# Two steps of the cross attention placed between the last tiles of the feed-forward before it

### What is the reference?

```python
x = x + tanh(g_xattn[0]) * L0_xattn(layernorm(x), ctx, ...)
x = x + tanh(g_ffn[0])   * L0_ffn(layernorm(x), ...)        # relu(x w1 + b1) w2, two experts and a shared one
x = x + tanh(g_xattn[1]) * L1_xattn(layernorm(x), ctx, mask, ...)
x = x + tanh(g_ffn[1])   * L1_ffn(layernorm(x), ...)        # the expert mixture

def L1_xattn(x, context, mask, ...):
    xn, cn = ln(x, ln1_s, ln1_b), ln(context, lnc_s, lnc_b)
    q = heads(xn @ Wq);  k, v = heads(cn @ Wkv)             # 16 heads of 64
    k, v = concat(null_k, k), concat(null_v, v)             # the null key comes first
    sim = where(mask, (q * 16 ** -0.5) @ k.T, -max)
    out = softmax(sim) @ v
    return ln(merge(out) @ Wo, lno_s, lno_b)
```

### What does the change do?

Steps 0 and 1 (`AHEAD = 2`) leave the loop of steps. The transposes of the first group's normalised rows come one tile earlier (u = 18), query 0 behind up tile 20, the null scores behind 21, scores 0 behind 22, query 1 behind 23; the first key product and scores 1 come ahead of down tile 21, the second key product ahead of down tile 22, and query 2 behind the last down tile. From u = 18 on the up products alternate between banks 4 and 6, since banks 0 to 3 and 5 go to the scores and queries. The probabilities of even steps go to the place of `ctx`, as those of `hraw` are still in use. The second group's output with its statistics, and its scaling, move on VectorE into step 2. The functions `scores` to `moe_bias` of TensorE and `query_out` to `high_part` of ScalarE are defined earlier with their text unchanged, apart from two lines in `probabilities`; "..." marks where they are cut.

```diff
--- before.py
+++ after.py
@@ -30,14 +30,15 @@
 
 
 
+AHEAD = 2
 ROWS_1, NULL_1 = 3, 5
 UNITS = {**{k: [("k", k)] for k in range(6)}, **{k: [("v", k - 6)] for k in range(6, 13)},
          13: [("k", 6), ("v", 7)], 14: [("k", 7)]}
 
 
 def misc_order():
-    order = ["q0", "ns_0"]
-    for k in range(STEPS):
+    order = ["q0", "ns_0", "q1", "k_0", "k_1", "q2"]
+    for k in range(AHEAD, STEPS):
         order += [f"{kind}_{n}" for kind, n in UNITS.get(k, [])]
         if k + 1 < STEPS:
             order.append(f"q{k + 1}")
@@ -166,7 +167,8 @@
         cnT = sb("cnT", [P, B * P])
         xnT = [pair(0), pair(1)]
         ns0 = sb("ns0", [P, B, HEADS])
-        pr = [[free[2 * k + r].rearrange("p (b n) -> p b n", b=GB) for r in range(2)] for k in range(2)]
+        pr = [[ctx[:, r * GB:(r + 1) * GB, :] for r in range(2)],
+              [free[2 + r].rearrange("p (b n) -> p b n", b=GB) for r in range(2)]]
         qT, oT = free[4:6], free[6:8]
         nmx = sb("nmx", [P, 2, 8])
         nm = sb("nm", [P, 2, 8])
@@ -176,7 +178,7 @@
         rt = sb("rt", [P, 8])
         rr = sb("rr", [P, 2, 8])
         p0n = sb("p0n", [P, B, HEADS])
-        p0T = ctx[0:HEADS, 0:GB, :].rearrange("p b n -> p (b n)")
+        p0T = ctxT[0:HEADS, 0:N]
         pT = [[plain(4 + 2 * k + r) for r in range(2)] for k in range(2)]
         z = [cn[:, g * GB:(g + 1) * GB, :] for g in range(NG)]
         xb = xm0
@@ -287,7 +289,7 @@
             return (side_act if who == "act" else side_dve), sum(entry[2] == who for entry in SIDE[:n + 1])
 
         def up_bank(u):
-            return 3 + (u + 1) % 3
+            return 3 + (u + 1) % 3 if u < 18 else 4 + 2 * (u % 2)
 
         def h1_bank(m):
             return 2 * (m % 2)
@@ -442,13 +444,11 @@
                 pool.tensor_tensor(xr[:, GRP[g], :], xr[:, GRP[g], :], rep(bs2row[:, :], GB),
                                    op=ALU.add).then_inc(xb4_ready, 1)
 
-            for k in range(STEPS + 2):
-                if k >= 2:
-                    normalise(k - 2)
-                    null_prob(k - 2)
-                if k == 0:
+            for k in range(AHEAD, STEPS + 2):
+                normalise(k - 2)
+                null_prob(k - 2)
+                if k == 2:
                     power()
-                if k == 1:
                     attention_input(1)
                 if k in (12, 14):
                     power()
@@ -626,7 +626,9 @@
                 kind, c = j // FC, (j + 8) % 12
                 pe.wait_ge(fT_sb, 3 * g + kind + 1)
                 if u >= 3:
-                    pe.wait_ge(h_raw, u - 2)
+                    pe.wait_ge(h_raw, u - 2 if u < 20 else u - 1)
+                if u == 19:
+                    pe.wait_ge(x2_ready, 1)
                 if g == 0:
                     pe.wait_ge(w1_lo, kind + 1)
                 product(bank[up_bank(u)][:, :], [w[:, c, :] for w in w1s], fT[g][kind]).then_inc(up_full, 1)
@@ -671,6 +673,141 @@
                 g, hp = divmod(s, PAIRS)
                 pe.wait_ge(xnT_sb, g + 1)
                 product(bank[5][:, :], [w[:, hp, :] for w in wqc], xnT[g]).then_inc(misc_full, 1)
+
...
             pe.wait_ge(sm_ready, NG)
             for u in range(24 + LAG):
@@ -691,158 +828,29 @@
                 if u == 17:
                     pe.wait_ge(fT_sb, 4)
                     context_rows(1)
-                if u == 19:
+                if u == 18:
                     attention_rows(0)
+                if u == 20:
+                    query(0)
+                if u == 21:
+                    null_scores(0)
+                if u == 22:
+                    pe.wait_ge(prep, NPREP)
+                    pe.wait_ge(late_consts, NLATE)
+                    pe.wait_ge(*side_read("v6"))
+                    pe.wait_ge(*side_read("cn1"))
+                    scores(0)
+                if u == 23:
+                    query(1)
+                if u == 24:
+                    second_unit("k", 0)
+                    scores(1)
+                if u == 25:
+                    second_unit("k", 1)
                 if u >= LAG:
                     mlp_down(u - LAG)
-                if u == 24:
-                    pe.wait_ge(h_raw, 23)
-                    pe.wait_ge(*side_read("wq1"))
-                    query(0)
-                if u == 25:
-                    null_scores(0)
-
-
...
-            pe.wait_ge(prep, NPREP)
-            pe.wait_ge(late_consts, NLATE)
-            pe.wait_ge(*side_read("v6"))
-            pe.wait_ge(*side_read("cn1"))
-            for k in range(STEPS + 4):
+            query(2)
+            for k in range(AHEAD, STEPS + 4):
                 if k < STEPS:
                     scores(k)
                 if 3 <= k < STEPS + 3:
@@ -1023,6 +1031,53 @@
                 act.wait_ge(copied, value)
                 copy(xnT[g][0], raw[g]).then_inc(xn_hi, 1)
 
...
+            def probabilities(s):
+                act.wait_ge(d0_ready, s + 1)
+                if s >= 2:
+                    act.wait_ge(rr_ready, s - 1)
+                    act.wait_ge(p0n_ready, s - 1)
+                act.activation(pz[:, s % 2, :], d0[:, s % 2, :], ACT.Exp).then_inc(pz_ready, 1)
+                if s >= 2:
+                    act.wait_ge(pT_full, 2 * (s - 1))
+                if s == 1:
+                    act.wait_ge(dn_done, 24)
+                for r in range(2):
+                    for b in range(GB):
+                        i = 4 * r + b
+                        act.activation(pr[s % 2][r][:, b, :], b4(2 * (s % 2) + r)[:, b, :], ACT.Exp,
+                                       bias=nm[:, s % 2, i:i + 1],
+                                       accum_out=rs[:, s % 2, i:i + 1]).then_inc(exp_done, 1)
+
...
             for u in range(24):
                 if u == 3:
                     rows_out(0, 1)
@@ -1037,57 +1092,16 @@
                     side_out(SIDE_AT[u])
                 if u == 17:
                     context_out(1)
-                if u == 19:
+                if u == 18:
                     attention_rows(0)
-
...
-            query_out(0)
-            null_score_copy(0)
-            for k in range(STEPS + 4):
+                if u == 20:
+                    query_out(0)
+                if u == 21:
+                    null_score_copy(0)
+            query_out(1)
+            probabilities(0)
+            query_out(2)
+            for k in range(AHEAD, STEPS + 4):
                 if 1 <= k <= STEPS:
                     probabilities(k - 1)
                 if 3 <= k < STEPS + 3:
@@ -1463,13 +1477,16 @@
                 dve.tensor_tensor(x3T[g][1], bank[5][:, :], x3T[g][0].bitcast(fp32),
                                   op=ALU.subtract).then_inc(misc_read, 1)
 
-            for k in range(STEPS + 3):
-                if 2 <= k < STEPS + 2:
+            for s in range(AHEAD):
+                shift(s)
+                second_out("k", s)
+            for k in range(AHEAD, STEPS + 3):
+                if k < STEPS + 2:
                     sums(k - 2)
+                if k == 2:
+                    mlp_output(1)
                 if k < STEPS:
                     shift(k)
-                if k == 0:
-                    mlp_output(1)
                 if k == 12:
                     output_copy()
                 for kind, n in UNITS.get(k, []):
```

More of the change, by code:

```diff
@@ L673, in query @@
                 product(bank[5][:, :], [w[:, hp, :] for w in wqc], xnT[g]).then_inc(misc_full, 1)
[L675 to L693, removed]
-                if u == 19:
-                    attention_rows(0)
-                if u >= LAG:
-                    mlp_down(u - LAG)
-                if u == 24:
-                    pe.wait_ge(h_raw, 23)
-                    pe.wait_ge(*side_read("wq1"))
-                    query(0)
-                if u == 25:
-                    null_scores(0)
             def scores(s):
@@ L839, in moe_bias @@
                               start=False, stop=False, skip_group_check=True)
-            pe.wait_ge(prep, NPREP)
-            pe.wait_ge(late_consts, NLATE)
-            pe.wait_ge(*side_read("v6"))
-            pe.wait_ge(*side_read("cn1"))
-            for k in range(STEPS + 4):
+            pe.wait_ge(sm_ready, NG)
+            for u in range(24 + LAG):
+                if u == 3:
+                    mlp_rows(0, 1)
+                    mlp_rows(0, 2)
+                if u == 2:
+                    pe.wait_ge(x1_ready, NG)
+                if u < 24:
+                    mlp_up(u)
+                if u == 7:
+                    mlp_rows(1, 0)
+                if u == 9:
+                    mlp_rows(1, 1)
+                    mlp_rows(1, 2)
+                if u in SIDE_AT:
+                    side_work(SIDE_AT[u])
+                if u == 17:
+                    pe.wait_ge(fT_sb, 4)
+                    context_rows(1)
+                if u == 18:
+                    attention_rows(0)
+                if u == 20:
[15 more added lines that the diff above has]
+                    second_unit("k", 1)
```

(25 more changed lines are left out.)

### What does the profiler show before the change?

The page is one execution under the profiler, slowest core; times in us unless marked ns, Lnnn a source line. Parts: engine busy times, 40 slices in busy tenths (PEclk is TensorE's granted clock), DMA queues, the critical chain, the costliest instruction groups (busy, mean ns, idle before and its releaser), DMA issues.

```text
span 280.7 us, 4843 instructions
## 1 busy us (share of the span) xinstructions
PE 241.0 (86%) x1694; PEld 187.2 (67%) x1694; DVE 171.5 (61%) x496; ACT 131.3 (47%) x427; POOL 77.9 (28%) x104
## 2 busy tenths in 40 slices
PE   0888999999996788899999999678578669997995
PEld 0555687779994455677777676447467457976884
DVE  2888792244304357676677767585736677696563
ACT  2386834544630445766677675055423302533220
POOL 4213823001200333344455351352460053000000
PEclk9999999999999659999999999797999979999999
DMA  6950002000022000000000000000000000000001
GB/s 198 389 233 0 2 1 86 0 0 2 0 86 84 1 1 0 4 0 2 0 2 4 0 4 0 0 2 0 1 2 1 0 2 0 0 0 4 37 0 40
DMA packets 3084, 8.36 MB, mean 30 GB/s; under 512 B 610, under 2 KB 1012, under 8 KB 3060
## 3 DMA queue, kind: packets, MB, share of 16 engines
q1 hardware_dynamic: 2772, 7.72, 7.6%
q10 hardware_dynamic: 288, 0.33, 0.3%
HBM read 7.52 MB, written 0.52 MB: 29 GB/s over the span
## 4 chain that ended last, share of the span: by engine, by line
PE 65%; DVE 20%; ACT 6%; POOL 4%; issue 3%; DMA 1%; DVEq 0%; ACTq 0%; POOLq 0%
PE bank L643 8%; PE bank L474 6%; PE bank L544 6%; PE bank L476 5%; PE bank L475 5%; PE bank L719 5%; PE bank L755 4%; PE bank L728 4%; PE bank L831 3%; PE bank L540 3%; PE bank L742 3%; DVE stats L1143 2%; DVE xh L1158 2%; DVE kT L1351 1%; DVE kT L1447 1%
## 5 line engine op out<-in xcount | busy, mean ns | idle before, releaser
L905 ACT ACTIVATE tiles<-bank 128x512 f32<-128x512 f32 x34 | 20.8, 613 | 53.9 <-PE bank L476 46.7
L1071 ACT ACTIVATE tiles<-bank,nm 128x128 f32<-128x128 f32 x128 | 44.8, 381 | 1.0 <-PE bank L728 1.0
L418 POOL TENSOR_TENSOR tiles<-tiles,rr 128x512 f32<-128x512 f32 x32 | 32.6, 1041 | 32.7 <-DVE rr L1340 32.7
L1346 DVE COPY turned_raw<-bank 128x512 f32<-128x512 f32 x32 | 22.0, 686 | 26.8 <-PE bank L728 26.8
L355 POOL TENSOR_TENSOR rstd<-ve,mhalf 128x4 f32<-128x4 f32 x12 | 12.2, 1018 | 80.0 <-DVE ve L1148 79.9
L1071 ACT ACTIVATION_READ_ACCUMULATOR tiles<-bank,nm 128x1 f32 x128 | 28.4, 222 | 0.0
L474 PE MATMUL bank<-turned,ups 128*128 128x512 f32 x60 | 28.4, 473 | 0.0
L643 PEld LDWEIGHTS bank<-w,tiles 128*128 128x128 f32 x192 | 24.6, 191 | 4.9 <-issue 4.1
L1079 ACT ACTIVATE kT<-bank,cols 128x512 f32<-128x512 f32 x18 | 12.3, 686 | 32.2 <-PE bank L476 32.2
L728 PEld LDWEIGHTS bank<-ident,tiles 128*128 128x128 f32 x128 | 15.8, 144 | 15.9 <-POOL tiles L418 9.4
L1011 ACT ACTIVATE tiles<-bank,cols 128x512 f32<-128x512 f32 x24 | 16.5, 687 | 20.9 <-PE bank L476 20.6
(11 more groups left out here) (210 smaller groups left out, 468.9 us busy)
## 6 DMA issues: line engine op xcount, KB each, us to landing
ups_raw<-in_we SPq DMA_DIRECT2D x2, 576.0 KB, 4.5
ups_raw<-in_w SPq DMA_DIRECT2D x1, 768.0 KB, 9.3
w<-in_w SPq DMA_DIRECT2D x1, 768.0 KB, 11.5
late<-in_we SPq DMA_DIRECT2D x1, 576.0 KB, 3.6
xr<-in_x SPq DMA_DIRECT2D x2, 256.0 KB, 4.2
ctx<-in_ctx SPq DMA_DIRECT2D x1, 512.0 KB, 6.2
late<-in_wkT SPq DMA_DIRECT2D x1, 512.0 KB, 7.0
ups_raw<-in_wvT SPq DMA_DIRECT2D x1, 512.0 KB, 9.8
```

The costliest lines, as they stand in the source:

```text
L418: pool.tensor_tensor(pr[s % 2][r], pr[s % 2][r], bc(rr[:, s % 2, 4 * r:4 * r + 4], P), op=ALU.mult).then_inc(pn_ready, 1)
L1071: act.activation(pr[s % 2][r][:, b, :], b4(2 * (s % 2) + r)[:, b, :], ACT.Exp, bias=nm[:, s % 2, i:i + 1], accum_out=rs[:, s % 2, i:i + 1] ...
L1346: dve.tensor_copy(pT[s % 2][r], bank[4][:, :]).then_inc(pT_sb, 1)
```

### How long did it take before?

| | us |
|---|---|
| median of three runs | 282.23 (281.61 to 282.79) |
| the profiled execution's own time | 282.51 |
| its span in the trace | 280.7 |
| busy TensorE / VectorE / ScalarE / GpSimd | 241.0 / 171.5 / 131.3 / 77.9 |

### Faster or slower?

Change in run time: -3.3%.

The changed kernel takes 274.33 us (271.51 to 274.74, four executions) against 282.51 us (281.61 to 285.37) measured beside it: ratio 0.967, interval 0.958 to 0.977. The profiled execution took 273.95 us, its span is 272.2 us. The forecast was 274.3 us.

A forecast was written before the change was run, and what follows sets the result against it. TensorE bounds the feed-forward until 86.47 us, then starves; 86.47 + 5.3 + 0.7 + 0.7 = 93.2 puts step 2's score products 8.0 us earlier. With other effects cancelling and the gain reaching the end: 274.3 us, between 271.5 and 278.0.

The forecast's parts named there:

- 5.3 us of moved products, a query and a copy: Before step 2's score products: 5.3 us moved, query 0.7, copy about 0.65; they begin at 93.2 instead of 101.19 us.
- The two remaining PSUM banks and the earlier row transposes: Feed-forward's last tiles: two up-product banks instead of three and earlier transposes should wait for nothing.
- steps 2 and 3 lose the low clock: Steps 2 and 3: score products of 2.10 us go back to about 0.95, taken as cancelling the moved work.
- the cost of VectorE's work moved into step 2: Step 2: second group's output and statistics cost little, scalings delay step 3; taken as cancelled by the lost low clock.
- The moved output and statistics: Step 2: start at 91.8 us, take about 2.2 us, end as step 2's scores do, so cost little.
- The four row scalings: Behind step 2's copies: they delay step 3 by at most 1.1 us.
- all clock: Rival, set with the experiments: the gain is mostly the avoided low clock; old kernel kept busy takes 275 to 277 us.
- all order: Rival, set with the experiments: the second group's new place on VectorE and GpSimd alone gives 274 to 276 us.

### Why the forecast came out, and which step of it did not

**The main cause.** At the start of the cross attention TensorE waited for VectorE and ScalarE: for the shift, the key copy and the query copy of each of the first two steps. Now the feed-forward's last products lie in those waits. This was shown by taking the rest away: with VectorE's new order and a full clock, but with the two steps still behind the feed-forward, the kernel leads the old one by 3.85 us at step 5 and takes 277.6 us; the changed kernel at a full clock leads by 7.59 there. (Step 5 began at 120.50 us before and at 113.75 after, which is 6.75; a second execution of the changed kernel, at a full clock, took 31.70 instead of 32.54 us from step 0 to step 5, which is 0.84 more.) The difference, 3.7 us, is the covering. Of the 3.85 us, 2.89 are the clock, measured on the old kernel with only its waits filled, and the other 1.0 is VectorE's order. Covering and order are together 4.7 us, the distance of the two kernels at equal mean clock (278.9 and 274.2 us).

How these 4.7 us divide depends on which part is taken away. At that clock the covering with VectorE's work put back takes 276.3 us (middle of three executions), and the order alone 277.7 (one execution). So the covering is worth 2.6 us without the new order and 3.5 with it, the order 1.2 without the covering and 2.1 with it. The covering is the larger part either way. Some of the order's 2.1 is clock again: with the work put back the next query waited for it for 3.0 us, and TensorE ran at 0.50 behind that.

The rest of the 8.2 us is clock, as far as the record shows: the old kernel's profiled execution ran at a mean of 0.964, the changed one's at 0.981, and the old kernel took 282.5 us in executions at 0.964 and 278.7 to 278.9 at 0.982. How far the change itself raises the mean clock is not shown, since executions of one program range from 0.981 to 0.994.

The Trainium skill's page "Perfetto Trace Analysis", section "Optimization Strategy", names this: where the most-contended engine changes over time, "performance may be improved by interleaving those regimes". This trace agrees: TensorE worked 1.04 us between 87.7 and 92.3 us before, and 4.60 us after.

**What the forecast had right.** It added 5.3 us of moved products, a query and a copy to the feed-forward's end and put step 2's score products at 93.2 us instead of 101.19; they begin at 93.12. It did not divide these 8 us. By the start of step 2's mask product, 2.0 of them are the old kernel's low clock (gained by filling its waits with products that nobody reads), 2.2 VectorE's order (gained by adding that order to the filled kernel), and 3.9 the covering (what the changed kernel has beyond that). The two remaining PSUM banks and the earlier row transposes cost nothing: up, down and moved products follow one another without a gap.

**The step that failed.** The forecast said that steps 2 and 3 lose the low clock, and that this cancels the cost of VectorE's work moved into step 2. Instead 1.3 us of the lead of 8.06 us at step 2 were gone by step 5. A step's time here runs from its mask product to the next step's:

- Step 2 did gain from the clock: 6.57 us before, 5.65 us when the old kernel's clock was held full. That is 0.92 in the lead's favour. Step 3 had nothing to gain, as the old kernel's clock was full there already (1.00 from 107 to 114 us).
- The moved output and statistics ended as step 2's scores did, as forecast, but GpSimd's addition that follows them did not: VectorE's small `nm` took 0.76 instead of 0.17 us, ending with it. Cost 0.59. The old kernel with the new order and its waits filled agrees: `nm` took 0.62 us in step 2, and that step 6.09 instead of 5.65.
- The four row scalings now lie ahead of step 3's sums: step 3 takes 7.82 us at a full clock, 7.02 before. Cost 0.8; the forecast's bound was 1.1. The moved work does this, as step 3 takes 7.8 us in the old kernel with only the new order too, and 7.02 in the changed kernel with the order put back. The chain there goes through the scalings (1.10 us) and through `nm` (0.96); how the 0.8 divides between them is not shown.
- The low clock came back at 106 to 110 us. Cost 0.84, the 32.54 - 31.70 us between two executions of the same program.

The sum is 0.92 - 0.59 - 0.80 - 0.84 = -1.3 us. It did not show in the time, since between steps 13 and 15 the profiled execution of the old kernel had two low stretches and the new one's only one, worth 1.8 us the other way. So the near-exact total is in part luck: between 271.5 and 274.7 us the changed kernel's executions differ by more than the missed step. The distance of 8.2 us owes more to it: on a second chip, where the old kernel's median was 279.67 us, the two lie 5.7 us apart by their medians.

**What also fell.** The gain is not all clock: the old kernel with TensorE kept busy, at full clock throughout its first steps, gained 2.0 us at step 2 and took 279.4 us. Nor is it all order: with the order alone it took 279.1 us. With VectorE's work put back in the changed kernel, ahead of the second key copy, it took 276.5 us, still 3 us less than the old kernel on that chip.

### What carries over to other kernels?

Where one stage is a solid run of products and the next begins with short products between copies, put the next one's first steps between the last tiles of the stage before; price it by adding the moved products to the stage's end. Then look at which other work the move shifts, and at what every engine's follower does: the 0.59 us came from GpSimd, two instructions behind the work that was priced. When comparing such kernels, set executions of equal mean granted clock side by side: 4.7 us of the 8.2 are the change's own. That is a coarse measure, as one program differed by 2.2 us at one mean clock, so take several executions.

### What did the runs show of the hardware?

**A small VectorE operation waits out GpSimd.** The timeline of the changed kernel:

```profile
83.92 0.17 DVE L1343 TENSOR_TENSOR nm<-nmx,ns 128x8 f32<-128x8 f32 x1
...
95.12 1.27 POOL L414 TENSOR_TENSOR xma<-xr,bt 128x512 f32<-128x512 f32 x1
95.65 0.76 DVE L1343 TENSOR_TENSOR nm<-nmx,ns 128x8 f32<-128x8 f32 x1
...
100.82 2.04 POOL L420 TENSOR_TENSOR tiles<-tiles,rr 128x512 f32<-128x512 f32 x2 [4.44 <-DVE rr L1354]
...
101.94 0.94 DVE L1343 TENSOR_TENSOR nm<-nmx,ns 128x8 f32<-128x8 f32 x1
```

Eight elements a partition take 0.17 us when GpSimd is idle (83.92). The other two end at 96.41 and 102.88, each 0.02 us behind GpSimd (96.39 and 102.86). The Trainium skill's page "SBUF — State Buffer", section "SBUF: two separate sides", says that a VectorE operation with two SBUF inputs and a GpSimd operation that reads SBUF share a port pair under "an exclusive lock, not a bandwidth split". Both durations agree.

**The low clock comes in stretches, and not always the same ones.** In a low stretch TensorE's granted clock is 0.50, 1.2 of 2.4 GHz, and 16 score products take 2.08 us instead of 1.19. It followed a wait of 3.0 us in the changed kernel with VectorE's work put back (91.64 to 94.59, then 0.50). In the kernel before it came only after a query of 1.0 us at full clock behind a wait of 3.6 us. In the changed kernel's first profile it followed shorter waits of 1.1 and 0.7 us at 102 to 106 us, while a second execution of the same program, with the same waits, kept 1.00 there. The Trainium skill's page "TensorE: Matmul & The Clock Gate", section "What's actually happening", says that "the default state is throttled, and activity releases the throttle". The run with the 3.0 us wait agrees. What decides between two executions of one program is not settled by these runs.
